# Four cross-attention blocks: the pick tables move from GpSimd and ScalarE to VectorE, and the order of the work is planned anew

### Which function is being tuned?

```python
# block 0: 16 heads of 8; causal self-attention over x, and over all of the context
q, k_self, v_self = split(ln(x) @ w_qkv + b_qkv); k_ctx, v_ctx = split(ctx @ w_ckv + b_ckv)
attn = softmax(where(mask, q @ concat(k_self, k_ctx).T / sqrt(8), -inf))
x = x + attn @ concat(v_self, v_ctx)
x = x + gelu(ln(ln(x)) @ w1 + b1) @ w2 + b2
# block 1: self-attention, cross-attention (16 heads of 8), gated feed-forward
x = x + attention(ln(x), ln(x)) @ Wo1 + bo1
x = x + attention(ln(x), ctx) @ Wo2 + bo2
lin, g = split(ln(x) @ Wff1 + bff1)
x = x + (lin * (g * sigmoid(1.702 * g))) @ Wff2 + bff2
# block 2: one-head attention over x, then over ctx, each with residual and norm, then two dense layers
# block 3: one-head attention over the context
```

### What was edited?

The memsets that clear the two pick tables move from GpSimd to VectorE, and the copies that fill them from ScalarE to VectorE. The two small memsets of `st` stand at the head of VectorE's stream instead of in the job `ident32`. ScalarE no longer waits for its own copy of the accumulated values to raise a second semaphore; TensorE's transpose waits for the semaphore that the copy itself raises. In the plan, some durations are new (a wait of 0.085 us before most TensorE jobs, 0.5 for a bias addition, 0.55 for `rstd`, the begin of ScalarE at 4.45), the demanded density of TensorE's work is 0.62 instead of 0.46 behind the start of the last layers, and the offsets in `AHEAD` are given for each of the 28 rounds instead of for each of 7 passes; the whole table is another, so the order of all engines, the banks and the fillers come out anew.

```diff
-BEGIN = {"PE": 1.95, "ACT": 3.2, "DVE": 0.95, "POOL": 1.9, "SP": 2.7}
+BEGIN = {"PE": 1.95, "ACT": 4.45, "DVE": 0.8, "POOL": 1.9, "SP": 2.7}
...
+WAKE = 0.085
...
+LAST_DENSITY = 0.62
...
     if what in ("S", "nm", "ST", "PV", "acc", "out"):
-        return (what, *PASSES[job[1] // GROUPS])
+        return (what, job[1])
...
-        add(("rstd", k, t), None, [("POOL", 0.532)], [("mom", k, t)], 0.0)
+        add(("rstd", k, t), None, [("POOL", 0.55)], [("mom", k, t)], 0.0)
...
-        add(("pzero", side), None, [("POOL", 1.3)], [])
-        add(("sels", side), None, [("ACT", 1.4)], [("pzero", side)])
+        add(("pzero", side), None, [("DVE", 0.65)], [])
+        add(("sels", side), None, [("DVE", 1.0)], [("pzero", side)])
...
-            add(("bias", "b2", t), None, [("POOL", 0.413)], [("hat", 2, t)])
+            add(("bias", "b2", t), None, [("POOL", 0.5)], [("hat", 2, t)])
...
-                start = max(at, clock[e] + MODE_SWITCH * (small_tiles(j) != tiled))
+                wake = 0.0 if j[0] in ("turn", "pt", "pv", "PV") else WAKE
+                start = max(at + wake, clock[e] + MODE_SWITCH * (small_tiles(j) != tiled))
...
-                    start = max(start, free[unit])
+                    start = max(start, free[unit] + wake)
...
+    last_layers = starts[(("Sd", "m", 0), 0)]
...
-        while area(at - WINDOW, at) < DENSITY * WINDOW:
+        while area(at - WINDOW, at) < (LAST_DENSITY if at > last_layers else DENSITY) * WINDOW:
...
             elif what == "out":
                 c = job[1]
-                pe.wait_ge(acc_copied, c + 1)
+                await_taken(pe, ("acc", c))
...
                 act.copy(acc_s[:, c % 2, :], ps[:, 0:HT]).then_inc(frees(job), 1)
-                await_taken(act, job)
-                act.sem_inc(acc_copied, 1)
...
-            elif what == "sels":
-                side = job[1]
-                act.wait_ge(picks_cleared, nth[("POOL", ("pzero", side))])
...
-                    act.copy(rows_of, identb.rearrange("p (pair par k r) -> p pair par k r", par=2, k=1, r=DH)
-                                    .to_broadcast([P, PAIRS, 2, n, DH])).then_inc(picks_set[side], 1)
...
             if what == "ident32":
-                dve.memset(st[:, :, 6:8], 0.0).then_inc(eps_set, 1)
-                dve.memset(st[:, :, 8:9], D * EPS).then_inc(eps_set, 1)
...
+            elif what == "pzero":
+                dve.memset(picks[job[1]][:].bitcast(F32), 0.0).then_inc(picks_cleared, 1)
+            elif what == "sels":
+                side = job[1]
+                dve.wait_ge(consts, 5)
+                dve.wait_ge(picks_cleared, nth[("DVE", ("pzero", side))])
+                for term, slots in enumerate(Q_SLOTS if side == "q" else K_SLOTS):
...
+                    dve.tensor_copy(rows_of, identb.rearrange("p (pair par k r) -> p pair par k r", par=2, k=1, r=DH)
+                                    .to_broadcast([P, PAIRS, 2, n, DH])).then_inc(picks_set[side], 1)
...
         def _(dve):
+            dve.memset(st[:, :, 6:8], 0.0).then_inc(eps_set, 1)
+            dve.memset(st[:, :, 8:9], D * EPS).then_inc(eps_set, 1)
             for job in ORDER["DVE"]:
                 dve_job(dve, job)
...
-            elif what == "pzero":
-                pool.memset(picks[job[1]][:].bitcast(F32), 0.0).then_inc(picks_cleared, 1)
```

More of the change, by code:

```diff
@@ L193 @@
 AHEAD = {
[6 rows of a table removed]
-    ("acc", 0, 1, None): -182.25, ("acc", 1, 0, 0): -263.5, ("acc", 1, 0, 1): 719.25, ("acc", 1, 1, None): 2968.75,
-    ("acc", 2, 1, None): 421, ("att", 0): -8.75, ("att", 1): 14.25, ("att", 2): 39.25, ("att", 3): -484,
[4 rows of a table removed]
-    ("bias", "m", 1): 91.25, ("colx",): -39.5, ("ctxT",): 393.75, ("ffn", 0, 0): -20.5, ("ffn", 0, 1): -202.5,
-    ("ffn", 0, 2): 266.75, ("ffn", 0, 3): 203.75, ("ffn", 1, 0): -28, ("ffn", 1, 1): 101.5, ("ffn", 1, 2): 269,
-    ("ffn", 1, 3): -7049, ("gate", 0): -228.75, ("gate", 1): 59.5, ("gate", 2): -45.75, ("gate", 3): 43,
@@ L209 @@
[L209 to L218, removed]
@@ L219 @@
-    ("later",): -113.5, ("lin", 0): 3.5, ("lin", 2): -3.5, ("lin", 3): -52.5, ("load", "bc0"): -20.25,
-    ("load", "ctx"): 4.25, ("load", "mask"): -580.5, ("load", "rows"): -4.25, ("load", "w0"): -1224.5,
[3 rows of a table removed]
-    ("mid", "q", 1, 1): -1617.5, ("mid", "q", 2, 0): 30.25, ("mid", "q", 2, 1): -4153.25, ("mom", 0, 0): -588.75,
-    ("mom", 0, 1): 5.5, ("mom", 0, 2): 57, ("mom", 1, 0): -35.75, ("mom", 1, 1): 2.25, ("mom", 1, 2): 64.25,
-    ("mom", 1, 3): -2361.25, ("mom", 10, 0): 25.75, ("mom", 10, 1): 353.5, ("mom", 2, 0): -107, ("mom", 2, 1): -33.5,
@@ L227 @@
[L227 to L235, removed]
[4 rows of a table removed]
-    ("rstd", 0, 0): 5.25, ("rstd", 0, 2): 7.75, ("rstd", 0, 3): -47.25, ("rstd", 1, 0): -0.5, ("rstd", 1, 1): 28,
@@ L241 @@
[L241 to L255, removed]
@@ L256 @@
-    ("turn", 12, 3): 427, ("turn", 2, 0): -155.5, ("turn", 2, 1): 258.5, ("turn", 2, 2): 5, ("turn", 2, 3): 5,
-    ("turn", 3, 0): -1367.25, ("turn", 3, 1): -4938.5, ("turn", 3, 2): -1.25, ("turn", 3, 3): 171.25,
-    ("turn", 4, 0): -41.5, ("turn", 4, 2): -274.25, ("turn", 4, 3): 934.75, ("turn", 5, 0): 24.5,
-    ("turn", 5, 2): 692.75, ("turn", 5, 3): -0.75, ("turn", 7, 0): -765.25, ("turn", 7, 1): -107.75,
-    ("turn", 7, 2): 623.75, ("turn", 7, 3): -259.75, ("turn", 8, 0): 29.5, ("turn", 8, 1): 29.5, ("turn", 9, 1): -56,
[5 rows of a table removed]
[14 rows of a table added]
@@ new lines @@
+    ("Sd", "m", 1): -8, ("acc", 0): 4.5, ("acc", 1): 138.75, ("acc", 11): -211.5, ("acc", 12): 1.75, ("acc", 13): -1,
+    ("acc", 14): 41.75, ("acc", 15): 5, ("acc", 16): -29.75, ("acc", 17): 104.5, ("acc", 18): -255, ("acc", 2): 27.75,
+    ("acc", 20): 64, ("acc", 22): 78.75, ("acc", 23): -28.25, ("acc", 25): 133, ("acc", 26): 655.75,
+    ("acc", 27): -15.75, ("acc", 3): 51.5, ("acc", 4): -52.25, ("acc", 5): -1.5, ("acc", 7): -781.75,
+    ("acc", 8): 5.75, ("acc", 9): 1, ("att", 0): -4, ("att", 1): -1353, ("att", 2): 20.5, ("att", 3): -542.5,
[4 rows of a table added]
@@ new lines @@
+    ("colx",): 3.25, ("ctxT",): -15.75, ("ffn", 0, 0): -67.75, ("ffn", 0, 1): -0.5, ("ffn", 0, 2): 29.25,
+    ("ffn", 0, 3): 5.5, ("ffn", 1, 0): -358.5, ("ffn", 1, 1): -27.75, ("ffn", 1, 2): 425.25, ("ffn", 1, 3): -6125,
+    ("gate", 0): 44, ("gate", 1): -514.25, ("gate", 2): -1088.5, ("gate", 3): -225, ("h1", 0): -1.75,
+    ("h1", 1): 137.75, ("h2", 0): -157.25, ("h2", 1): -556.75, ("hat", 0, 0): -776, ("hat", 0, 1): 451.5,
+    ("hat", 0, 2): -1122.5, ("hat", 0, 3): -138, ("hat", 1, 0): 2282.5, ("hat", 1, 1): 1553.5, ("hat", 1, 2): 119.75,
@@ new lines @@
+    ("hat", 1, 3): -414.5, ("hat", 10, 0): -8.75, ("hat", 10, 1): -247.5, ("hat", 2, 1): -24.25,
+    ("hat", 2, 2): -424.5, ("hat", 2, 3): -4218.25, ("hat", 3, 0): 375, ("hat", 3, 1): 1.5, ("hat", 3, 2): -6354.5,
+    ("hat", 3, 3): -1500, ("hat", 4, 0): -70.75, ("hat", 4, 1): 15.25, ("hat", 4, 2): -38.75, ("hat", 4, 3): 0.5,
+    ("hat", 5, 0): 4.5, ("hat", 5, 1): -68.25, ("hat", 5, 2): 4.25, ("hat", 5, 3): -94, ("hat", 6, 0): 376.75,
+    ("hat", 7, 0): -12, ("hat", 8, 0): 125.75, ("hat", 8, 1): -244.75, ("hat", 9, 0): 796, ("hat", 9, 1): -195.75,
@@ new lines @@
+    ("head_cols",): 36.5, ("hid", 0): 1135, ("hid", 1): -1988.25, ("hid", 2): -421.25, ("hid", 3): -2.5,
[3 rows of a table added]
+    ("lin", 1): -70.75, ("lin", 2): 385.25, ("load", "bc0"): 13.5, ("load", "ctx"): -1244, ("load", "mask"): -24.25,
+    ("load", "rows"): 124.75, ("load", "w0"): -220.5, ("load", "w1"): 42, ("load", "x0"): 484.75,
+    ("load", "x1"): -529.5, ("mask",): -8, ("mid", "k", 0, 1): 3.75, ("mid", "k", 1, 0): 10.5,
+    ("mid", "k", 1, 1): -10.25, ("mid", "kc", 0): 728.75, ("mid", "kc", 1): -1, ("mid", "q", 0, 0): -2.75,
@@ new lines @@
+    ("mid", "q", 0, 1): -138, ("mid", "q", 1, 0): -69.75, ("mid", "q", 2, 0): -1.25, ("mid", "q", 2, 1): 1.75,
+    ("mom", 0, 0): 493, ("mom", 0, 1): 35.25, ("mom", 0, 2): 57.5, ("mom", 1, 0): -20.75, ("mom", 1, 1): -1314.25,
+    ("mom", 1, 2): -13.5, ("mom", 1, 3): -3545, ("mom", 10, 0): 4.25, ("mom", 10, 1): -10.5, ("mom", 2, 0): -8,
+    ("mom", 2, 1): 142.5, ("mom", 2, 2): -113, ("mom", 2, 3): -143.75, ("mom", 3, 0): -4.75, ("mom", 3, 1): -61.75,
+    ("mom", 3, 2): -51.25, ("mom", 3, 3): -2793, ("mom", 4, 0): 103, ("mom", 4, 1): -15, ("mom", 4, 2): -391,
@@ new lines @@
+    ("mom", 4, 3): -56.75, ("mom", 5, 0): -162.75, ("mom", 5, 1): -32.25, ("mom", 5, 2): -39.25, ("mom", 5, 3): -76,
+    ("mom", 6, 0): -723.5, ("mom", 6, 1): -608, ("mom", 7, 0): 110.5, ("mom", 7, 1): -10, ("mom", 8, 0): 100.25,
+    ("mom", 8, 1): -123.25, ("mom", 9, 0): -12.25, ("mom", 9, 1): -2.75, ("nm", 0): 2280.25, ("nm", 11): -1.75,
[3 rows of a table added]
+    ("nm", 8): 798, ("nm", 9): 2971.75, ("nma", 10): 18, ("nma", 8): -5.5, ("nma", 9): 345.75,
+    ("ones", "k", 0, 1): 34.5, ("ones", "kc", 1): -2, ("out", 0): 440.5, ("out", 1): 88.25, ("out", 10): 43.25,
@@ new lines @@
```

(50 more changed lines are left out.)

### Where does the old version spend its time?

The page is one execution under the profiler, slowest core; times in us unless marked ns, Lnnn a source line. Parts: engine busy times, 40 slices in busy tenths (PEclk is TensorE's granted clock), DMA queues, the critical chain, the costliest instruction groups (busy, mean ns, idle before and its releaser), DMA issues.

```text
span 262.5 us, 6751 instructions; the slowest of 8 cores (259.3 to 262.5 us)
## 1 busy us (share of the span) xinstructions
PE 239.9 (91%) x2296; PEld 156.7 (60%) x2296; DVE 181.1 (69%) x497; ACT 166.8 (64%) x303; POOL 68.5 (26%) x199
## 2 busy tenths in 40 slices
PE   6598999999999979999999999999999999986875
PEld 3385876665566638665664544454565659855643
DVE  4458979989881369898888987755656375536562
ACT  5953875575769737577987857777667745341352
POOL 7129532112211303412231141103112221015230
PEclk9689999999999999999999999999999999998699
DMA  4693162300000000001200000300000000000000
GB/s 134 157 278 113 53 166 64 39 0 2 4 2 0 2 0 4 0 23 41 63 0 2 2 0 16 108 2 1 4 2 0 2 0 2 1 2 1 0 0 22
DMA packets 9767, 8.64 MB, mean 33 GB/s; under 512 B 2189, under 2 KB 9351, under 8 KB 9607
## 3 DMA queue, kind: packets, MB, share of 16 engines
q1 hardware_dynamic: 9111, 7.66, 11.1%
q10 hardware_dynamic: 624, 0.54, 0.7%
HBM read 6.26 MB, written 1.94 MB: 31 GB/s over the span
## 4 chain that ended last, share of the span: by engine, by line
PE 73%; DVE 9%; ACT 7%; issue 6%; POOL 3%; ACTq 1%; POOLq 0%; DVEq 0%
PE psum L1126 12%; PE psum L1095 11%; PE psum L1058 7%; PE psum L1023 7%; PE psum L1147 4%; DVE mx L1632 3%; PE psum L1050 3%; PE psum L1122 3%; PE psum L1164 3%; PE psum L975 2%; PE psum L1054 2%; PE psum L1267 2%; PE psum L1074 2%; PE psum L1097 1%; PE psum L1219 1%
## 5 line engine op out<-in xcount | busy, mean ns | idle before, releaser
L1632 DVE TENSOR_REDUCE mx<-psum 128x2 f32<-128x308 f32 (+5 forms) x176 | 95.0, 583 | 20.8 <-PE psum L1050 8.9
L1455 ACT ACTIVATE E<-psum 128x1024 f32<-128x1024 f32 (+1 forms) x72 | 68.4, 975 | 19.3 <-PE psum L1095 12.9
L1095 PE MATMUL psum<-q_stack,k_stack 100*128 100x256 bf16 (+1 forms) x224 | 34.2, 265 | 0.0
L1126 PE MATMUL psum<-E,v_self 128*9 128x256 f32 (+1 forms) x448 | 33.0, 366 | 0.2
L1058 PE MATMUL psum<-k_stack,q_stack 100*128 100x512 bf16 (+3 forms) x96 | 28.1, 327 | 1.0 <-ACT q_stack L1422 0.3
L1923 POOL TENSOR_TENSOR rs<-mv,nhalf 128x1 f32<-128x1 f32 x34 | 19.1, 565 | 38.0 <-DVE mv L1592 37.7
L1941 POOL TENSOR_SCALAR nm<-mx 128x8 bf16<-128x8 f32 x28 | 6.7, 241 | 79.6 <-DVE mx L1632 54.1
L1443 ACT COPY q_stack<-psum 4x512 bf16<-4x512 bf16 x28 | 16.0, 571 | 15.1 <-PE psum L1074 14.5
L1095 PEld LDWEIGHTS psum<-q_stack,k_stack 100*128 100x128 bf16 x224 | 20.9, 97 | 6.7 <-issue 1.9
L1058 PEld LDWEIGHTS psum<-k_stack,q_stack 100*128 100x128 bf16 x96 | 9.1, 97 | 13.7 <-issue 9.7
L1227 PE MATMUL psum<-identb 128*128 128x256 bf16 x79 | 14.5, 311 | 2.0 <-POOL nhalf L1967 2.0
(11 more groups left out here) (220 smaller groups left out, 476.3 us busy)
## 6 DMA issues: line engine op xcount, KB each, us to landing
wset<-in_weights SPq DMA_DIRECT2D x1, 1664.0 KB, 14.3
q_stack<-q_scratch SPq DMA_DIRECT2D x6, 192.0 KB, 3.4
bc<-in_bc SPq DMA_DIRECT2D x1, 960.0 KB, 10.0
wset<-in_weights SPq DMA_DIRECT2D x1, 832.0 KB, 7.2
q_scratch<-parts SPq DMA_DIRECT2D x3, 192.0 KB, 2.1
q_scratch<-parts SPq DMA_DIRECT2D x3, 128.0 KB, 2.0
k_stack<-k_scratch SPq DMA_DIRECT2D x2, 192.0 KB, 4.6
x<-in_x SPq DMA_DIRECT2D x2, 128.0 KB, 3.4
```

What stands on the lines that cost most here:

```text
L1095: mm = pe.matmul(ps[:, j * HT:j * HT + HT - q0], k, q, start=True, stop=not masked)
L1126: mm = pe.matmul(o, v, e[:, j, 0:HT - q0], start=first, stop=last, tile_position=(0, KB * j), skip_group_check=True)
L1455: r = act.activation(e[:, :, 0:m], ps.rearrange("p (j t) -> p j t", j=4)[:, :, 0:m], ACT.Exp)
L1632: dve.tensor_reduce(o, src, AX.X, ALU.max).then_inc(frees(job), 1)
```

### How fast was the old version?

| what | value |
|---|---|
| time, median of 3 runs | 264.89 us (264.4 to 265.15) |
| the profiled execution's own time | 264.3 us |
| span of the profiled core (slowest, core 1) | 262.5 us |
| spans of the eight cores | 259.3 to 262.5 us |
| mean granted TensorE clock of the eight cores | 0.972 to 1.000 |
| TensorE busy | 239.9 us, 91% |
| VectorE busy | 181.1 us, 69% |
| ScalarE busy | 166.8 us, 64% |
| GpSimd busy | 68.5 us, 26% |
| share of TensorE in the chain that ended last | 73% |

### Did it help?

Faster: a run takes 1.4% less time than it did.

The changed kernel takes 260.62 us in the median (260.56 to 262.39, 4 runs) against 264.88 us before (264.4 to 265.15, 4 runs). The ratio is 0.9857, 95% interval 0.9813 to 0.9901: about 1.4% faster. The profiled execution took 260.61 us, with a span of 258.8 us on its slowest core.

A forecast was written before the change was run, and what follows sets the result against it. TensorE was taken to set the pace from 33 to 230 us, with chains of short steps at the ends. The sum was 264.9 - 2.0 - 1.0 - 0.5 = 261.4 us, range 258.7 to 264.3.

The forecast's parts named there:

- The opening: Opening, pick tables on VectorE: first projection about 1.2 us earlier, evacuation spared another 1.4 us; 2.0 of 2.6 us kept.
- the allowance for VectorE: Opening: VectorE takes on 3.3 us by planned durations and may delay its normalisation, so 2.0 of 2.6 us kept.
- The last layers: 237 to 250 us: full clock would return at most 2.4 us; more filler matmuls hold it partly, counted 1.0 us.
- The middle: 33 to 230 us, TensorE nearly always busy: better order and release without ScalarE's self-wait find little, 0.5 us.
- The way to the other side: Body: new offsets make TensorE wait for maxima or buffers, giving back 4.5 us, time 265.9 us; slower given 0.09.

### Why was the prediction right in its sum, and what its steps missed?

It forecast 261.4 us from three gains: 2.0 us in the opening, 1.0 in the last layers, 0.5 in the middle. The kernel took 260.62 us. The gains of the change's parts were larger than forecast, and its new order gave some of them back. Of the 3.7 us between the spans of the slowest cores (262.5 and 258.8 us), 1.3 us lie ahead of the first exponential (it starts at 26.5 instead of 27.8 us), 0.3 us from there to the first one-head scores, and 2.1 us behind them: the opening brought less than forecast and the last layers more. So the closeness of the sum is in part luck.

**Main cause.** On its slowest core the kernel reaches the last layers 1.6 us earlier and needs 2.1 us less in them, at full clock. The added fillers keep that clock, the tables on VectorE and the missing self-wait bring the earlier start, and the new order gives part of it back. With the old order kept and everything else of the change made, the kernel took 259.21 us (ratio 0.9789) against 264.97. Built up in steps in that order, the ratio falls to 0.9956 by the added fillers (1.2 us), to 0.9857 by the tables on VectorE (2.6 us) and to 0.9789 by the missing self-wait (1.8 us, of which 1.0 us on every core; the rest comes with a lower clock on single cores in three of the four runs that had the self-wait). The new order then costs 1.4 us by the medians and 1.8 us by the ratios: the whole change stands at 260.62 us, ratio 0.9857.

| kernel | time, us | ratio |
|---|---|---|
| before, fillers of the last layers added | 264.01 | 0.9956 |
| and the tables on VectorE | 261.2 | 0.9857 |
| and no self-wait | 259.21 | 0.9789 |
| and the new plan (the change) | 260.62 | 0.9857 |

**The opening, step missed.** The prediction had the first projection start 1.2 us earlier and its evacuation wait 1.4 us less. The evacuation came 0.80 us earlier, but the projection started at 8.26 us, 0.11 us later than before, and the first pick only 0.45 us earlier. In its reading of the rows it also had other work between the pieces of the second table; the row shows the three copies without a break, 2.81 us from 7.90. The failed step is the allowance for VectorE: it took 3.3 us from the program's planned durations, while the rows show 1.06 us for each clear and 1.43 and 1.47 us for the fills, 5.02 us together, of which both clears and one fill stand ahead of the first normalisation. The move still pays 1.1 to 1.5 us in the new order and 2.6 in the old one, more than the 0.45 us at the first pick, since it also evens out the cores, some of which ran the first picks at about half the rate of the others: with the tables put back in the new order, seven of eight cores were slow there instead of three, and between cores of the same rate the move was worth only 0.5 to 0.6 us. In the old order with the added fillers, first scores began at 17.3 to 19.3 us before the tables' move and at 16.7 to 17.1 us after it, on all cores. With six fillers instead of two ahead of the first pick the slowest picks went from 3.54 to 2.37 us, but the time (260.47 us) did not move beyond its interval, and why the rate rises later on some cores stays open.

Moving the clears also freed VectorE of a wait that the prediction overlooked. In the kernel before, the second normalisation ran beside GpSimd's clear of a table:

```profile
4.22 0.34 DVE L1608 TENSOR_SCALAR tm<-x,mv,rs 128x128 f32<-128x128 f32 x1 [0.27 <-POOL rs L1923]
...
4.66 1.09 POOL L1874 MEMSET picks_k<- 128x1200 f32 x1
4.74 1.19 DVE L1608 TENSOR_SCALAR tm<-x,mv,rs 128x128 f32<-128x128 f32 x1 [0.18 <-POOL rs L1923]
```

The same instruction took 0.34 us alone and 1.19 us beside the clear, ending just behind it; in the changed kernel both take 0.34 to 0.35 us, and with the tables put back the second takes 1.09 us again. The Trainium skill, "SBUF — State Buffer", section "SBUF: two separate sides", states that VectorE, in some modes, and GpSimd take a shared pair of ports as an exclusive lock for a whole instruction; the trace agrees, with 1.19 against 0.34 us.

**The last layers, step held, counted too low.** The forecast was that full clock returns part of 2.4 us, counted as 1.0 us. The slowest core's last stretch shrank from 32.3 to 30.2 us; taking the added fillers out of the changed kernel cost 0.8 to 1.3 us on that stretch, and adding them alone to the kernel before gave 1.2 us. The fillers did not queue ahead of real work: cores at full clock need 30.1 to 30.4 us with and without them.

**The middle, right as a net, but not in its parts.** The prediction saw TensorE busy for 189.95 of 197.00 us and counted 0.5 us for the new order and the release of the accumulated values. From the first exponential to the first one-head scores the kernel before needed 202.4 to 202.6 us and the changed one 201.9 to 202.1. In the old order, the tables on VectorE took about 0.5 us off this stretch (202.0 us), and the release another 1.0 to 1.1 us (200.9 to 201.0); the new order gave about 1.1 us back. Only part of the release's gain is seen where it was looked for. This is the one-line view of the transposes that follow the copy, in the old order with the self-wait and without it, with TensorE's idle time ahead of their matmuls and weight loads by releaser (us, times):

```profile
  ACTq L1481: 3.4, 9
```

```profile
  ACT acc_s L1478: 2.9, 8
```

That is 0.5 us, and what was gained elsewhere is not shown. In the changed kernel the same view has 0.9 us in 3 waits for the copy and 2.2 us more with no releaser, so there the order has moved these waits as well.

**The way to the other side, real, but smaller.** The prediction feared 4.5 us of new waits in the middle from the new order. The new order did cost about 1.1 us there (201.9 to 202.1 against 200.9 to 201.0 us). Five of eight cores had been 0.6 us ahead at the first exponential (25.3 against 25.9 us with the old order) and ended 0.3 us later (257.5 against 257.2); the other three lost another 1.3 us at the first picks.

### What carries over to other kernels?

When a change moves work and also plans the order anew, run the moved work in the old order as well: here that was the faster kernel, by 1.4 us. On eight cores, what makes one core differ (here the clock in a sparse stretch and the pace of the first picks) sets the time, so compare the cores of one run with each other before comparing two kernels. Take durations of moved work from rows of the engine that will do it, and not from the plan.

### What did the runs show of the hardware?

TensorE's rate and the granted clock of the records part in the opening. The same 18 picks took 1.88 us on one core and 3.54 us on another, both with a granted clock of 1.00 over that stretch; fillers, which read only the identity, change their pace in the same way (four of them took 1.06, 0.83 and 0.62 us on three cores when the change was run without its new plan). The Trainium skill, "TensorE: Matmul & The Clock Gate", section "What's actually happening", states that the throttled state is the default and that activity releases it; the 3.54 against 1.88 us fit this, and its section "Seeing it yourself" states that recorded events of the clock can be unreliable, which fits the 1.00 beside both.

The clock can fall on one core and stay up on another that runs the same program. In the old order with the tables on VectorE, the added fillers and the self-wait, one core was granted 0.76 between 236 and 243 us and ended at 259.4 us, while another stayed at 1.00 and ended at 258.1; TensorE had been busy for 7.80 and 7.79 of the 8.10 us before. What decided between the two is not shown.
